# Attention: the q, k and v products of a slot put in one row, their copies moved among the first exponentials

## The edit

On TensorE both `project` calls and `values` come one behind the other, and `turn` 2 and 3 follow them instead of standing between them. On ScalarE the copies of q and k come after exponentials 1 and 2, and the copy of turn 3 comes before exponential 6 instead of after exponential 7. On VectorE `q_low` comes before the copy of turn 2, and `k_low` before the copy of turn 4 instead of after `add_output`.

```diff
@@ TensorE, slot
                         project(b, k + 1, 0)
-                    if "T" in work:
-                        turn(b, k - 1, 2)
-                    if "P" in work:
                         project(b, k + 1, 1)
-                    if "T" in work:
-                        turn(b, k - 1, 3)
                     if "V" in work:
                         values(b, k)
                     if "T" in work:
+                        turn(b, k - 1, 2)
+                        turn(b, k - 1, 3)
                         turn(b, k - 1, 4)
@@ ScalarE, slot
                         exponential(b, k, 1)
+                    if "P" in work:
+                        q_high(b, k + 1)
+                    if "S" in work:
                         exponential(b, k, 2)
                     if "T" in work:
                         turn_copy(b, k - 1, 1)
-                    if "S" in work:
-                        exponential(b, k, 3)
-                    if "P" in work:
-                        q_high(b, k + 1)
-                    if "S" in work:
-                        exponential(b, k, 4)
-                        exponential(b, k, 5)
                     if "P" in work:
                         k_high(b, k + 1)
                     if "S" in work:
+                        exponential(b, k, 3)
+                        exponential(b, k, 4)
+                        exponential(b, k, 5)
+                    if "T" in work:
+                        turn_copy(b, k - 1, 3)
+                    if "S" in work:
                         exponential(b, k, 6)
                         exponential(b, k, 7)
-                    if "T" in work:
-                        turn_copy(b, k - 1, 3)
@@ VectorE, slot
+                    if "P" in work:
+                        q_low(b, k + 1)
                     if "T" in work:
                         turn_copy(b, k - 1, 2)
                     if "P" in work:
-                        q_low(b, k + 1)
+                        k_low(b, k + 1)
                     if "T" in work:
                         turn_copy(b, k - 1, 4)
                     if "O" in work:
                         add_output(b, k - 3)
-                    if "P" in work:
-                        k_low(b, k + 1)
```

## The program it belongs to

```python
def attention(x):                      # x: normed stream, (8, 512, 128)
    q, k, v = split(x @ w_qkv)         # to (8, 16, 512, 64) each; q * 64**-0.5
    sim = einsum('bhid,bhjd->bhij', q, k) + bias
    sim = where(causal, -max, sim)
    attn = softmax(sim, axis=-1)
    out = einsum('bhij,bhjd->bhid', attn, v)
    return out.reshape(8, 512, 1024) @ w_out
```

## Where the time went without the edit

| | |
|---|---|
| time, median of 3 | 2116.03 us (2113.4 to 2116.92) |
| profiled execution: own time, span | 2115.69 us, 2113.9 us |
| busy over the span | PE 90%, PE weight load 70%, VectorE 83%, ScalarE 68%, GpSimd 6% |
| granted TensorE clock, mean | 0.955 |

### Profiler output for the unedited kernel

How to read it: one execution, slowest core, us unless ns; L and a number is a source line. 1 busy time by engine, 2 the same in 40 slices (tenths; PEclk the granted TensorE clock), 3 DMA queues, 4 the chain that set the end, 5 groups by cost and what they waited for, 6 DMA issues and landing times. The chain is left out here.

```text
span 2113.9 us, 44946 instructions
## 1 busy us (share of the span) xinstructions
PE 1902.0 (90%) x13345; PEld 1485.6 (70%) x13345; DVE 1756.8 (83%) x5183; ACT 1444.8 (68%) x3797; POOL 132.5 (6%) x124
## 2 busy tenths in 40 slices
PE   5989579999999999969988696899999999999589
PEld 4878457777777777747868474677777777777377
DVE  6867679999999999967875697799999999999687
ACT  3546167778778778845562584777787787788477
POOL 0012100000000000000020230000000000000042
PEclk9999779999999999989999697899999999999799
DMA  2002000000000000000010231000000000000032
GB/s 67 1 11 70 27 15 8 11 3 8 11 3 8 11 3 8 1 26 1 1 55 7 81 99 28 16 5 11 6 5 11 6 5 11 6 5 1 6 112 83
DMA packets 69838, 44.89 MB, mean 21 GB/s; under 512 B 9760, under 2 KB 62528, under 8 KB 69696
## 3 DMA queue, kind: packets, MB, share of 16 engines
q1 hardware_dynamic: 69696, 43.39, 7.2%
HBM read 32.80 MB, written 2.10 MB: 17 GB/s over the span
## 5 line engine op out<-in xcount | busy, mean ns | idle before, releaser
L513 ACT ACTIVATE a_prob<-a_prob,a_neg_max 128x512 f32<-128x512 f32 (+3 forms) x1024 | 571.6, 562 | 246.3 <-DVE a_neg_max L576 246.3
L576 DVE CUSTOM_DVE_ANT_0 a_prob<-bank,a_rel 128x512 f32<-128x512 f32 (+3 forms) x1024 | 430.4, 485 | 13.2 <-issue 9.5
L447 PE MATMUL bank<-ident,a_prob 128*128 128x128 f32 x2560 | 375.3, 278 | 14.7 <-DVE a_prob L605 7.3
L447 PEld LDWEIGHTS bank<-ident,a_prob 128*128 128x128 f32 x2560 | 291.1, 141 | 103.2 <-ACT a_pt L518 43.7
L605 DVE TENSOR_SCALAR a_prob<-a_prob,a_inv 128x512 f32<-128x512 f32 (+3 forms) x1024 | 314.7, 381 | 4.5
L464 PE MATMUL bank<-a_pt,a_v 128*64 128x512 f32 (+3 forms) x2048 | 303.9, 439 | 0.0
L464 PEld LDWEIGHTS bank<-a_pt,a_v 128*64 128x64 f32 x2048 | 135.5, 136 | 153.0 <-issue 119.3
L518 ACT COPY a_pt<-bank 128x512 f32<-128x512 f32 x384 | 218.2, 569 | 5.1 <-PE bank L447 5.1
L513 ACT ACTIVATION_READ_ACCUMULATOR a_prob<-a_prob,a_neg_max 128x1 f32 x1024 | 198.4, 194 | 0.0
L412 PE MATMUL bank<-a_k_pair,a_q_pair 64*128 64x128 f32 (+3 forms) x1024 | 181.5, 348 | 14.8 <-DVE a_k_pair L592 9.5
L583 DVE COPY a_pt<-bank 128x512 f32<-128x512 f32 x256 | 175.0, 683 | 7.7 <-PE bank L447 7.7
(11 more groups left out here) (240 smaller groups left out, 3708.9 us busy)
## 6 DMA issues: line engine op xcount, KB each, us to landing
t_w<-in_L_ffn_w SPq DMA_DIRECT2D x64, 256.0 KB, 3.8
early<-in_L_ffn_w SPq DMA_DIRECT2D x32, 256.0 KB, 3.1
a_xt_seq<-a_xt_hi SPq DMA_DIRECT2D x64, 64.0 KB, 1.8
a_xt_seq<-a_xt_lo SPq DMA_DIRECT2D x64, 64.0 KB, 1.9
x_tokens<-in_L_attn_x SPq DMA_DIRECT2D x4, 512.0 KB, 6.7
out<-x_tokens SPq DMA_DIRECT2D x8, 256.0 KB, 2.4
early<-in_L_attn_w_qkv SPq DMA_DIRECT2D x2, 512.0 KB, 4.8
a_wo<-in_L_attn_w_out SPq DMA_DIRECT2D x2, 512.0 KB, 5.6
```

The source lines that it names most:

```text
L447: ins = pe.transpose(turn_to[c][:, col:col + P], prob[:, ring, u, src:src + P], ident[:])
L513: nc.scalar.activation(tile, tile, ACT.Exp, bias=neg_max[:, ring, o:o + 1], scale=-1.0, accum_out=total[:, ring, o:o + 1]).then_inc(s_e, 1)
L576: nc.vector.tensor_tensor_reduce(out=prob[:, ring, u, at:at + size], in0=score_at(u, i), in1=rel[:, T - size:T], scale=-slope, scalar=-MAS ...
```

## Measured

New time over old: 1.0304, so slower.

| | before | after |
|---|---|---|
| time, median of 6 | 2115.28 us (2113.4 to 2116.92) | 2179.43 us (2178.01 to 2183.23) |
| ratio, 95% interval | | 1.0304 (1.0292 to 1.0316) |
| span of the profiled execution | 2113.9 us | 2176.2 us |

The kernel became 64 us slower. The whole of it lies inside the two attentions: from the first to the last reciprocal of an attention the traces show 628.67 and 628.96 us before, 661.17 and 660.51 us after, together 64.05 us more (the spans of the two profiled executions differ by 62.3 us). From reciprocal to reciprocal, a regular slot took 9.77 us before and 10.31 to 10.41 us after; a slot with `bn_stats` took about 10.89 us before and about 11.12 us after, and the slot behind such a one 10.6 to 10.9 us before and 11.0 to 11.4 us after.

A forecast was written before the change was run, and what follows sets the result against it. The prediction took the ScalarE and VectorE loop, 9.77 us a slot, as the bound, growing to about 10.23 us. 112 x 0.46 = 52 us plus some 2 us gave 2116 + 54 = 2170 us, range 2148 to 2198.

The forecast's parts named there:

- the copy delays the last exponential by 0.46 us: ScalarE, copy of turn 3 now before exponential 6: puts off what follows by 0.46 us, loop from 9.77 to about 10.23 us.
- 52 us over 112 slots: Both attentions, slots that have a turn and do not end in bn_stats: 112 x 0.46 = 52 us more.
- the copy is free in the 14 slots that end in `bn_stats`: ScalarE, 14 of 128 slots: the reciprocal came late there anyway, so the copy of turn 3 costs nothing.
- The further 2 us: The other slots, outside the 112: some 2 us more in all for later copies.
- a loop of about 10.0 us: TensorE, waiting for shift 7 with turns 2 and 3 undone: its loop estimated at about 10.0 us, longer than before.
- hidden behind 10.23: TensorE's loop of about 10.0 us adds nothing, as the ScalarE and VectorE loop takes about 10.23 us.
- VectorE gains nothing from the earlier copies of q and k: VectorE gets q earlier and loses that wait, but still waits for the last exponential; no time gained.
- The forecast of 54 us: Whole kernel: 52 us for the copy of turn 3 plus some 2 us for later copies, added to 2116 us.

## Afterwards

### Why the prediction was right in its direction, and short by one term

The kernel became slower, 2179.43 us against 2115.28, because the change lengthened two loops of the slot (one pair of heads) at once, and the longer one sets the pace. One goes over ScalarE: the copy of turn 3 was put among the eight exponentials, whose last one releases the reciprocal. With this alone (turns 2 and 3 put back between the products on TensorE) the kernel took 2161.6 us and a regular slot 10.26 us. The other goes over TensorE: the product of v, which has to wait for shift 7 (the last row maxima on VectorE), was put ahead of turns 2 and 3. With this alone (the copy of turn 3 put back behind the last exponential) it took 2174.16 us and a regular slot about 10.33 us. With both put back it took 2108.5 us and a slot 9.77 us. The two costs, 53.1 and 65.7 us over that kernel, do not add up: together they made 70.9 us. The 14 slots in which VectorE also takes statistics (`bn_stats`) differ: there VectorE's own work ends last and holds the reciprocal, and with TensorE's new order it waits 0.89 us for turn 2 within it.

Point by point:

- The prediction said that the copy delays the last exponential by 0.46 us, as it was hidden behind it before, and that this makes 52 us over 112 slots. This held. The stretch from exponential 0 to the reciprocal grew from 6.43 to 6.91 us, and the copy alone cost 2161.6 - 2108.5 = 53.1 us.
- It said that the copy is free in the 14 slots that end in `bn_stats`. This held too: with TensorE's old order they took 10.39 us with the copy among the exponentials and 10.38 us without. The further 2 us that the prediction added for later copies in the other slots were not measured apart.
- It said that TensorE waits for shift 7 with turns 2 and 3 undone, in a loop of about 10.0 us, "hidden behind 10.23". Here it failed: the mechanism was right, the size was not. With the copy of turn 3 put back, product of v to product of v took 755.40 - 745.03 = 10.37 us, 6.88 us of it TensorE's work from the product of v until shift 0 could begin, and 3.49 us the shifts. This loop is the longer of the two. On top of the copy, TensorE's order cost 2179.43 - 2161.6 = 17.8 us: 0.05 to 0.15 us in a regular slot, and 11.12 - 10.39 = 0.73 us in one with `bn_stats`, where VectorE waits for turn 2; that wait has no term in the prediction.
- That the loop is long because of the wait, and not because q and k stand in a row, was shown by moving only the product of v behind turns 2 and 3, with the copy also put back: 2106.98 us, slot 9.78 us.
- It said that VectorE gains nothing from the earlier copies of q and k, as it still waits for the last exponential. In the regular slots this held. It missed that in a slot with `bn_stats` VectorE's own work ends last: with the copy of turn 3 and turns 2 and 3 put back these slots took 10.38 us against 10.89, and the kernel 2108.5 us against 2115.04 for the kernel before, 6.5 us less. No run separates ScalarE's early copies from VectorE's new order.
- Taken one behind the other, the measured steps are -6.5 us (early copies and VectorE's order), +53.1 (copy of turn 3) and +17.8 (TensorE's order), together 64.4 us. This is no check of the parts, as each step starts from the time that the one before it reached. The forecast of 54 us lacked the last term and the first; that the first, of opposite sign, made up for part of the last was luck.

The prediction does not work out its 10.0 us, so why that step was 0.37 us short stays open. One piece is easily lost when a loop is added up from the ends of matmuls in the profile. With the copy of turn 3 put back, the pair of matmuls that ends the first scores is shown from 751.32 to 751.72, and shift 0, for which VectorE had been idle, starts at 751.91. The Trainium skill, page "Perfetto Trace Analysis", section "Per-instruction lifecycle: what the profiler-reported window actually captures", says that a matmul's end there is computed from its size and that the semaphore is pushed only after PSUM has acknowledged the write, outside the window. The trace agrees on the order, but this tail is hardly any of the 0.19 us: the semaphore is recorded as raised at 751.73, 0.01 us behind the shown end, and the rest passes before VectorE starts.

Nor does the busy share tell which loop binds. TensorE was busy for 69.53 of 70 us before and for 66.41 after, yet it is after the change that its wait for shift 7 is part of the loop that sets the regular slot. The Trainium skill, page "Perfetto Trace Analysis", section "Identifying the Most-Contended Engine", holds matmul busy time a poor measure of how close a kernel is to the limit, for another reason, that pipelined matmuls look smaller in a trace; these two numbers do not test that reason.

### What to carry to other kernels

In a software pipeline on several engines, add up every closed loop from wait to wait, not only the engine that is fullest: an operation is free where it stands in the shade of another engine's work (a copy behind the last exponential) and costs time inside the loop (0.49 us a slot here, for a copy that is shown with 0.58 us). Put the product that waits longest behind work that is ready; moved ahead of such work, it makes that work part of the loop (with v ahead of turns 2 and 3 the kernel took 2174.16 us, with v behind them 2106.98). When two loops are nearly equal, undo each cause alone and both together, since each alone hides the other (53 and 66 us alone, 71 us together).

### What the runs showed of the hardware

In the kernel after, a copy of 0.56 us on ScalarE put off the next exponential by only 0.46 us (744.62 to 745.08). With the copy of turn 3 moved from behind the exponentials to among them, and nothing else changed, the regular slot grew from 9.77 to 10.26 us. With the copy of turn 3 put back, VectorE, idle for TensorE, began 0.19 us after the end that the profile shows for the matmul pair (751.72 to 751.91), though the semaphore was raised 0.01 us after it. The granted clock stayed at 1.00 in the stretch from 720 to 790 us in all six kernels, also in the two in which TensorE stopped for shift 7 in nearly every slot.
